# A mixture-of-experts kernel whose 46 expert tiles in two groups become 39 tiles in one group, run as two drained runs

**Profile.** One profiled execution on the slowest core, in us unless ns is written; L12 is line 12 of the kernel. 1 busy time (PEld: TensorE's weight loads), 2 busy tenths in 40 slices (PEclk: granted clock), 3 DMA queues, 4 the chain that ended last, 5 costly groups with the idle time before them and its releaser, 6 DMA issues.

```text
span 264.8 us, 5558 instructions
## 1 busy us (share of the span) xinstructions
PE 235.4 (89%) x1649; PEld 185.3 (70%) x1649; DVE 168.1 (63%) x522; ACT 135.3 (51%) x310; POOL 140.3 (53%) x175
## 2 busy tenths in 40 slices
PE   7798989999999999899568999999999999999900
PEld 4586453565576546734557689999999999999800
DVE  3797958876776659678587146793446333367745
ACT  4338364433935762354442256656666656666420
POOL 3599426147588850037761735444477764445520
PEclk9999999999999999999997999999999999999965
DMA  7910891282334210002225226444453381797365
GB/s 225 347 53 2 309 311 39 82 300 74 88 119 120 85 37 0 2 20 99 102 99 160 99 87 195 122 120 121 123 168 108 108 274 66 255 352 251 136 200 182
DMA packets 25838, 37.35 MB, mean 141 GB/s; under 512 B 3498, under 2 KB 22955, under 8 KB 25715
## 3 DMA queue, kind: packets, MB, share of 16 engines
q1 hardware_dynamic: 21074, 19.91, 24.7%
q0 software_dynamic: 3744, 10.24, 10.7%
q10 hardware_dynamic: 992, 6.84, 7.5%
HBM read 24.64 MB, written 18.39 MB: 163 GB/s over the span
## 4 chain that ended last, share of the span: by engine, by line
PE 60%; issue 11%; DVE 10%; POOL 10%; ACT 4%; DMA 4%; ACTq 0%; POOLq 0%; DVEq 0%
PE pG L1325 12%; PE pA L1325 11%; PE pM L1325 9%; POOL y_rows L604 9%; PE pM L1393 4%; PE pA L1352 3%; PE pA L1431 3%; PE pA L1445 3%; PE pA L1451 2%; PE pA L1654 2%; ACT prob L689 2%; PE pA L1460 2%; PE pA L1686 2%; PE pA L1466 2%; DMA yc<-y_rows 1%
## 5 line engine op out<-in xcount | busy, mean ns | idle before, releaser
L604 POOL DMA_INDIRECT y_rows<-y_sb,dst_i x46 | 46.0, 1001 | 41.3 <-ACT y_sb L844 37.1
L1265 DVE TENSOR_TENSOR hT_lo<-pA,hT_hi 128x256 fp32r<-128x256 f32 x46 | 19.5, 425 | 43.1 <-ACT hT_hi L838 42.9
L925 DVE TENSOR_REDUCE mx<-pM 128x4 f32<-128x308 f32 x64 | 27.6, 473 | 15.5 <-PE pM L1393 14.9
L596 POOL DMA_INDIRECT slots<-z2a,pos_u x16 | 16.0, 1001 | 25.0 <-DVE pos_u L1163 20.5
L831 ACT ACTIVATE h_sb<-pM 128x256 f32<-128x256 f32 x46 | 17.7, 384 | 21.9 <-PE pM L1325 21.4
L1325 PE MATMUL pM<-win_hi,xT_hi 128*128 x92 | 26.2, 285 | 0.0
L1325 PE MATMUL pM<-win_lo,xT_hi 128*128 x92 | 26.1, 283 | 0.0
L1325 PE MATMUL pM<-win_hi,xT_lo 128*128 x92 | 26.0, 283 | 0.0
L844 ACT ACTIVATE y_sb<-pA 128x256 f32<-128x256 f32 x46 | 17.7, 384 | 16.1 <-PE pA L1325 16.1
L1325 PE MATMUL pA<-wout_hi,hT_lo 128*128 x92 | 25.9, 282 | 0.0
L1325 PE MATMUL pA<-wout_lo,hT_hi 128*128 x92 | 25.9, 281 | 0.0
(11 more groups left out here) (271 smaller groups left out, 653.9 us busy)
## 6 DMA issues: line engine op xcount, KB each, us to landing
xg<-slots SPq DMA_DIRECT2D x46, 128.5 KB, 2.3
slots<-in_empty ACTq DMA_DIRECT2D x1, 3983.5 KB, 14.8
x_sb<-in_x SPq DMA_DIRECT2D x4, 512.0 KB, 7.3
stage<-in_w_in SPq DMA_DIRECT2D x8, 256.0 KB, 2.7
stage<-in_w_out SPq DMA_DIRECT2D x8, 256.0 KB, 2.7
slots<-in_empty ACTq DMA_DIRECT2D x1, 1927.5 KB, 8.1
yc<-y_rows SPq DMA_DIRECT2D x6, 256.0 KB, 4.7
out<-x_sb SPq DMA_DIRECT2D x6, 256.0 KB, 2.2
```

Source lines behind the costliest of these rows:

```text
L596: pool.indirect_dma_start(out=slots[GROUP[s]], out_offset=bass.IndirectOffsetOnAxis(ap=pos_u[:, s, q:q + 1], axis=0), in_=z2[int(s > 0)][: ...
L604: pool.indirect_dma_start(out=y_rows[int(j >= JB)], out_offset=bass.IndirectOffsetOnAxis(ap=dst_i[:, j:j + 1], axis=0), in_=y_sb[:, j % YR ...
L925: nc.vector.tensor_reduce(dst[:, 2 * g:2 * g + 2, 2 * h:2 * h + 2], pM[:, g, 0:4 * KV].rearrange("p (r s n) -> p r s n", s=2, n=KV), AX_X, ...
L1265: nc.vector.tensor_tensor(hT_lo[:, j % 2, :], pS[:, 1, 0:D], hT_hi[:, j % 2, :].bitcast(F32), ALU.subtract).then_inc(h_lo, 1)
```

**Starting point.**

| | us |
|---|---|
| median of 3 runs | 268.22 |
| lowest and highest | 267.24, 268.35 |
| the profiled execution, its own time | 266.63 |
| its span in the profile | 264.8 |

**Reference program.**

```
x = x + tanh(g_xattn) * xattn(layernorm(x), ctx)
z = layernorm(x)                                  # 2048 tokens x 256
probs = softmax(z @ router_w); top_p, top_e = top_k(probs, 2)
for each of the 4096 (token, expert) pairs:
    y = gelu(z @ w_in[e] + b_in[e]) @ w_out[e] + b_out[e]
x = x + tanh(g_ffn) * sum over the token's two pairs of top_p * y
```

**Change tried.** All 4096 pairs become one group of at most 39 tiles (`ALL = (4096 - 8) // 128 + 8`). Places are handed out in four segments: full tiles of stage 0, the tiles that stage 0 opens, the tiles that stage 1 adds, the tiles that stage 2 adds. Since later tiles can hold rows of stage 2, SP waits for the rows of stages 1 and 2 before it loads tile 8. The tile loop runs on ACT, DVE and PE as two runs, tiles 0 to 7 with two drain steps, then tiles 8 to 38 from a new fill. `take_logits(3)`, `choose(2, ...)` on DVE and `ranks(2)` on PE move ahead of the loop, together with the new `room_left`; `count_third` and `place_pairs(2)` come behind step 0 of the first run, the list of experts behind steps 1 to 4. POOL sends all of stage 2 ahead of the first scatter.

```
-NT = [(PAIRS[n] - E) // P + E for n in range(2)]
-ALL = NT[0] + NT[1]
+ALL = (PAIRS - E) // P + E
+UPTO = [(SIZE[0] * P * TOPK - E) // P + E, ((SIZE[0] + SIZE[1]) * P * TOPK - E) // P + E, ALL]
-SEGS = 3 * E
+SEGS = 4 * E
-XRING = 14
+XRING = 12
-YC_AT = JB + 9
-COMBINE_AT = JB + 7
+YC_AT = UPTO[0] + 9
+COMBINE_AT = UPTO[0] + 7
-AFTER = {
-    "experts_1": 2, "take": 6, "choose_0": 7, "choose_1": 8,
-    "ranks": 9, "count": 9, "place": 10, "experts": 11, "gates": 22,
-}
+RUNS = [(0, PACK), (PACK, ALL)]
+AFTER = {"count": 0, "place": 0, "experts_1": 1, "gates": 16}
...
                 if j == PACK:
                     rows_sent(1)
-                if j == JB:
                     rows_sent(2)
...
-                if j >= YC_AT:
-                    sp.wait_ge(xT_ps, j - YC_AT + JB + 5)
+                if YC_AT <= j < YC_AT + SIZE[0] // 2:
+                    sp.wait_ge(xT_ps, j - YC_AT + UPTO[0] + 5)
                     load_outputs(j - YC_AT)
                 load_slots(j)
+            outputs_there(1)
+            for u in range(SIZE[0] // 2, GT[0] // 2):
+                load_outputs(u)
             for u in range(GT[0] // 2):
                 store(u)
-            outputs_there(1)
+            outputs_there(2)
...
             send_stage(0)
             send_stage(1)
-            for j in range(HOLD):
-                scatter(j)
-            number_rows(2, 0, 0)
-            number_rows(2, 0, 1)
-            for i in range(TOPK * SIZE[2]):
...
-            for j in range(HOLD + TOPK * SIZE[2], ALL):
+            send_stage(2)
+            for j in range(ALL):
                 scatter(j)
...
-                    act.dma_start(slots[b], a["empty"][0:NT[b] * P, :]).then_inc(s_fill[b], 16)
+                    rows = slice(b * ALL * P // 2, (b + 1) * ALL * P // 2)
+                    act.dma_start(slots[rows, :], a["empty"][rows, :]).then_inc(s_fill[b], 16)
...
+            def room_left():
+
+                new = seg[:, 2 * E:3 * E]
+                nc.vector.tensor_tensor(lead2[:], starts[:, 2 * E:3 * E], nt[:, E:2 * E], ALU.subtract)
+                link(nc.vector.tensor_tensor(last2[:], ends[:, 2 * E:3 * E], ends[:, E:2 * E], ALU.subtract))
+                link(nc.vector.tensor_tensor(lead2[:], lead2[:], lead[:], ALU.subtract))
+                nc.vector.scalar_tensor_tensor(out=last2[:], in0=new, scalar=0.5, in1=last2[:],
+                                               op0=ALU.is_ge, op1=ALU.mult)
+                link(nc.vector.scalar_tensor_tensor(out=lead2[:], in0=new, scalar=0.5, in1=lead2[:],
+                                                    op0=ALU.is_ge, op1=ALU.mult))
+                nc.vector.tensor_tensor(last2[:], last2[:], ends[:, E:2 * E], ALU.add)
+                link(nc.vector.tensor_tensor(lead2[:], lead2[:], lead[:], ALU.add))
+                nc.vector.tensor_scalar(limit[:, 2 * E:3 * E], last2[:], float(P), None, ALU.mult)
+                link(nc.vector.scalar_tensor_tensor(out=up[:, 1, :], in0=lead2[:], scalar=float(P), in1=tot2[:],
+                                                    op0=ALU.mult, op1=ALU.add))
...
             def count_third():
 
+                link(nc.vector.tensor_tensor(tot3[:], tot2[:], count(2), ALU.add))
+                ceil_tiles(tot3[:], 0)
+                link(nc.vector.tensor_tensor(seg[:, 3 * E:SEGS], nt[:, 0:E], nt[:, 2 * E:3 * E], ALU.subtract))
                 segments(SEGS)
...
             place_pairs(1)
+            room_left()
+            take_logits(3)
+            choose(2, 0)
+            choose(2, 1)
...
-            for j in range(ALL + 2):
-                if 1 <= j <= ALL:
+            for j, (j0, j1) in [(j, run) for run in RUNS for j in range(run[0], run[1] + 2)]:
+                if j == j0:
+                    x_low(j)
+                    x_low(j + 1)
+                if j0 + 1 <= j <= j1:
                     h_low(j - 1)
-                if j + 2 < ALL:
+                if j + 2 < j1:
                     x_low(j + 2)
...
                 if j == AFTER["count"]:
                     count_third()
                 if j == AFTER["place"]:
                     place_pairs(2)
+                if AFTER["experts_1"] <= j < AFTER["experts_1"] + 4:
+                    experts(1, (j - AFTER["experts_1"],))
...
             keep_busy(pA[:, 3, :], w_hi[0], 16)
+            ranks(2)
...
+            for j, (j0, j1) in [(j, run) for run in RUNS for j in range(run[0], run[1] + 2)]:
+                if j == j0:
+                    if j == PACK:
+                        keep_busy(pG[:, 0, :], w_hi[0], 6)
+                    transpose_x(j)
+                    keep_busy(pG[:, 0, :], w_hi[0], 3)
+                    transpose_x(j + 1)
+                    keep_busy(pG[:, 0, :], w_hi[0], 2)
+                if j < j1:
+                    if j in (0, PACK):
+                        pe.wait_ge(ex_ready, j // PACK + 1)
...
```

More of the change, by code:

```diff
@@ L272, in build @@
         pR = [pM, pS, pG]
-        slots = [nc.dram_tensor(f"slots{n}", [NT[n] * P, W], F32, kind="Internal").ap() for n in range(2)]
-        y_rows = [nc.dram_tensor(f"y_rows{n}", [PAIRS[0] + NT[n] * P, D], F32, kind="Internal").ap()
-                  for n in range(2)]
+        slots = nc.dram_tensor("slots", [ALL * P, W], F32, kind="Internal").ap()
+        y_rows = nc.dram_tensor("y_rows", [PAIRS + ALL * P, D], F32, kind="Internal").ap()
         s_x = [sem(f"s_x{b}") for b in range(BLOCKS)]
@@ L596, in send @@
                 pool.indirect_dma_start(
-                    out=slots[GROUP[s]], out_offset=bass.IndirectOffsetOnAxis(ap=pos_u[:, s, q:q + 1], axis=0),
+                    out=slots, out_offset=bass.IndirectOffsetOnAxis(ap=pos_u[:, s, q:q + 1], axis=0),
                     in_=z2[int(s > 0)][:, STAGES[s][0] % HT + t, :], in_offset=None,
@@ L604, in scatter @@
                 pool.indirect_dma_start(
-                    out=y_rows[int(j >= JB)], out_offset=bass.IndirectOffsetOnAxis(ap=dst_i[:, j:j + 1], axis=0),
+                    out=y_rows, out_offset=bass.IndirectOffsetOnAxis(ap=dst_i[:, j:j + 1], axis=0),
                     in_=y_sb[:, j % YRING, :], in_offset=None,
@@ L1117, in count_first @@
                 segments(2 * E)
-                nc.vector.tensor_scalar(limit[:], ends[:, 0:2 * E], float(P), None, ALU.mult)
+                nc.vector.tensor_scalar(limit[:, both], ends[:, both], float(P), None, ALU.mult)
                 link(nc.vector.tensor_tensor(lead[:], starts[:, E:2 * E], nt[:, 0:E], ALU.subtract))
-                link(nc.vector.scalar_tensor_tensor(out=up[:], in0=lead[:], scalar=float(P), in1=total[:],
+                link(nc.vector.scalar_tensor_tensor(out=up[:, 0, :], in0=lead[:], scalar=float(P), in1=total[:],
                                                     op0=ALU.mult, op1=ALU.add))
@@ L1278, in combine @@
                 last.then_inc((combined, out_ready)[k], 1)
-            x_low(0)
-            x_low(1)
-            for j in range(ALL + 2):
-                if 1 <= j <= ALL:
+            for j, (j0, j1) in [(j, run) for run in RUNS for j in range(run[0], run[1] + 2)]:
+                if j == j0:
+                    x_low(j)
+                    x_low(j + 1)
+                if j0 + 1 <= j <= j1:
                     h_low(j - 1)
-                if j + 2 < ALL:
+                if j + 2 < j1:
                     x_low(j + 2)
-                if AFTER["experts_1"] <= j < AFTER["experts_1"] + 4:
-                    experts(1, (j - AFTER["experts_1"],))
-                if j == AFTER["take"]:
-                    take_logits(3)
-                if j == AFTER["choose_0"]:
-                    choose(2, 0)
-                if j == AFTER["choose_1"]:
-                    choose(2, 1)
                 if j == AFTER["count"]:
@@ L1305, in _ @@
                     gates_start(1)
-                if COMBINE_AT <= j:
+                if COMBINE_AT <= j < COMBINE_AT + SIZE[0]:
                     combine((j - COMBINE_AT) // 2, (j - COMBINE_AT) % 2)
-            for at in range(ALL + 2 - COMBINE_AT, GT[0]):
+            for at in range(SIZE[0], GT[0]):
                 combine(at // 2, at % 2)
```

139 lines of the change are left out of this document (59 added, 80 removed).

**After the run.** The kernel now needs 3.0% less time.

The changed kernel takes 260.04 us (median of 4 runs, 258.95 to 260.99), the kernel before 268.29 us beside it (4 runs, 267.24 to 268.73): a ratio of 0.9697, interval 0.9646 to 0.9747. 260.5 us had been forecast. The profiled execution took 260.5 us with a span of 258.7; that of before took 266.63 with 264.8. So the two profiles differ by 6.1 us and the two medians by 8.25: before, the profile was an execution faster than its median by 1.7 us, and after, one slower than it by 0.5.

The account below looks back on a forecast made before the run. PE alone was taken to set the loop's pace. Tile 8 7.3 us later, less 14.8 for tiles and 0.2 for routing, made -7.7: profile 266.63 to 258.9, median 260.5 us with 1.6 added; 8-in-10 range 258.5 to 263.8.

Parts of the forecast that it names:

- Tiles removed: Tile loop: 46 tiles become 39, seven at 2.11 us each, 14.8 us gained, and 0.2 us more for routing moved away.
- The list of experts: DVE, in the loop: three parts grow from 0.74 to at most 1.31 us; taken as 0, up to 0.5 us together.
- Start +0.3: Ahead of the loop: room_left, logits copy and choose on DVE move the first transpose from 149.02 to about 149.3 us.
- The hole: Behind step 0: PE idles while DVE places stage 2 (4.14 us); +2.5 us in all, bounds 0 and 4.2.
- Drain 12.9: End of the first run: seven steps from tile 0 to 7, 3 x 2.11 plus 6.55 us, 12.9 us.
- the two cases of the earlier trace rows: PE's clock before the change: it fell at 141.0 after 1.9 us idle, but not after 3.1 us idle up to 128.6.
- Refill 8.4 behind the second layer of tile 7: Start of the second run: filler 1.5, first transpose to first layer 2.6, then 4.3 us to tile 8's second layer.
- Data path 172.9 for the rows, PE at 174.6: Tile 8's rows, by places, sends and load, land at 172.9 us; PE wants them at 174.6, covered by 1.7 us.
- this rival: Start of the second run: stage 2's rows come late, up to 2.7 us, 263.2 us at most; chance 0.12.
- Tail 0, scatters 0: End of kernel: last combines stay covered, tail unchanged; scatters of tiles 0 to 4 wait until about 169 us, costing nothing.
- Slower than before: First run stays at the lower clock throughout, 13.7 us more, 274.2 us; chance 0.04; slower overall 0.05.
- the first rival: Clock falls behind step 0 or in the drain: 1.75 us for one fall, 3.5 for both, 262.2 to 264.0; chance 0.17.

Follow-up runs that it names:

- tiles_46: The changed kernel with seven more tiles that hold no pairs (46), all else as changed: 277.02 us, ratio 1.0357 against the kernel before.
- changed_third: The changed kernel measured a third time, no edit, on another run's chip: 260.48 us (6 runs), ratio 0.9722; its profiled execution is its fastest, 259.09 us.
- fill_hole_again: The changed kernel with eight more filler matmuls ahead of the second transpose of h, measured a second time: 260.22 us, ratio 0.9724 against the kernel before.
- split_routing: The changed kernel with stage 2's places behind step 1, its count still behind step 0, the list of experts one step later: 259.15 us, ratio 0.9689.
- combined: The changed kernel with room_left behind step 0, stage 2's places behind step 1 and no filler between the two runs of tiles: 260.19 us, ratio 0.9684.
- room_later: The changed kernel with room_left behind the low halves of tiles 0 and 1, not ahead of stage 2's choice: 260.12 us, ratio 0.9725.

**Why the prediction was right.**

The time came out 0.5 us under the forecast and in its range, by the mechanism that was forecast: seven tiles less, and a costlier start. By its own terms, in the view of PE's timeline (forecast starts less 0.25 us):

- *Tiles removed, with the 0.2 us of routing that moved: -15.0.* Measured -15.1, and tiles_46 gives the seven back. In the second run the steps are 2.08 to 2.11 us with a longer one now and then, as before. The list of experts cost nothing on PE's path, as taken, but 0.9 us on that of the data (below).
- *Start +0.3.* It was +0.78, and the mis-sized part lies ahead of the change: places of stage 1 ended at 145.50 in place of 144.49, after the fall at 129. `room_left` and `choose` took 0.5 us less than I had worked out (1.3 and 2.9 for 1.8 and 2.85). In changed_third the first transpose stood at 149.08.
- *The hole.* Routing on DVE 4.37 us for 4.14, end of the hole 159.42 for 158.8; tile 0 at 160.10 for 159.15. In changed_third 158.50 and 159.09. It ended with `hT_lo`, as said. The 2.5 us of the sum hold the 0.3 of the later start; by the sum's own numbers PE idles 2.2 us (158.8 less 156.33, less the 0.3 of shift) and not the 2.4 that the rivals speak of. It was 2.13.
- *Drain 12.9.* In the profiled execution 14.22, in changed_third 12.88, in fill_hole_again 12.80. The step that failed in the profiled execution is the choice between the two cases of the earlier trace rows: I gave the fall behind the hole 0.17, and it shows in four of the seven profiles that have this hole. It cost 1.34 us of drain and 0.1 between the end of the hole and tile 0, set against changed_third; the rival had 1.75 for one fall.
- *Refill 8.4 behind the second layer of tile 7.* From tile 7 to tile 8 8.84 and 8.85 us in the two profiles; 0.8 of second layer and 8.4 make 9.2. The clock held here. The six fillers cost 1.3 us, and the kernel without them isn't measurably slower or faster.
- *Data path 172.9 for the rows, PE at 174.6.* Sends 10.1 us in place of 9.2, SP's load 3.65 us behind the last send's start (173.05) in place of 2.7, PE at 176.63. The mis-sized term is the sends: their 0.9 us come from the list of experts (last section). The 3.65 is not typical: the profiles in the table have 3.5 to 3.75 three times and 2.6 to 3.0 nine times. The rows came in time because PE was late as well; where split_routing and combined have PE earlier and the sends later, they were late by 1.0 and 2.4 us. So this rival's place was right, and its cover thinner than I had it.
- *Tail 0, scatters 0.* 12.05 us for 12.3; the first scatter stands at 170.66 (forecast 169), and nothing waits for it.
- *Slower than before* didn't come near: after each fall the clock was back within 4 us, or 7 in the long ones at 128.

In sum tile 8 stands at 183.16 for 181.25 in the profiled execution: 0.5 us of that come from the start, 0.45 from between the first transpose and tile 0, 1.3 from the drain, and the refill gives 0.35 back. The last scatter stands at 246.65 for 244.8. So this profile is 1.6 us longer than the 258.9 of the sum and near the first rival's 258.9 + 1.75 = 260.65 us, though 0.5 of it is the later start and not the fall behind the hole. In changed_third tile 8 stands at 180.82, 0.4 us early, and the last scatter at 245.18, since its second run is 0.8 us longer than the sum had it (the wait for rows at 225.56 lies there); its 259.09 us are near 258.9 by these two misses together.

That the median of 260.04 us came so near the forecast of 260.5 is in part luck. The sum held no fall but the one at 141 that the profile of before has, and came out 1.6 us too short for the profiled execution; the 1.6 us from profile to median that were added to it hid this, since the median after lies 0.5 us below its profile and not 1.6 above. That offset may itself be in part a matter of the clock: before, on the chip of changed_third, 267.41 us at 0.978 and 270.32 at 0.965. Why 266.63 at 0.972 was quicker than all eleven of those is open.

So the weak step is to have weighed the clock as a rival beside the sum, where every profile here without added filler has at least one fall of it, that of before included.

The Trainium skill, page "TensorE: Matmul & The Clock Gate", section "Loop structure matters more than you think", holds that a loop with a long wait, there for a DMA, between its matmuls runs them cold. On this the runs come down on its side more than the trace of before did: with all three holes filled the clock stays at 1.00 from 120 to 182 us and the median falls by 2.3 us. Yet of holes almost alike some were followed by a fall and some were not: the clock was 0.55 behind one of 2.13 us and 1.00 behind one of 1.92.

**What to carry to other kernels.**

Ask of a profiled execution whether it is a typical one: here executions of one kernel lie up to 3.6 us apart, more than most terms of the sum, and profiles of one kernel differ in how many falls of the clock they have and where. Where PE must wait for another engine, look at all the holes of the neighbourhood together: here one filled alone gained nothing that can be measured, three gave 2.3 us. And before a wait is shortened, look at what stands ready behind it: with the places a step later PE ran into the rows of stage 2.

**What was not expected of the hardware.**

- Of the seven profiles with the hole, the four with 2.12 or 2.13 us have a fall behind it and the three with 1.92 to 2.02 have none; those three have a fall at 141 or 142 instead, which none of the four has. Which of the two goes with which cause is open: no run changed the length of the hole alone by so little. In fill_hole_again and split_routing, whose hole is filled or nearly gone, the fall ahead of the loop lasts 6.7 and 6.8 us (127.2 to 134.0 in split_routing) in place of 3.4 (129.2 to 132.6 in the changed kernel). Nor is it known whether the kernel before has a fall there in some executions: there is one profile of it.
- Two of the eight sends of stage 2 take 1.13 and 1.66 us in place of 0.96. Each starts while DVE works on the list (the instructions at 159.68 and 161.65, 1.20 us on 1024 elements of one partition) and ends 0.83 to 0.85 us after that instruction; so it is in every profile of the table but that of before. In tiles_46, where the list has 1280 elements, these instructions take 1.47 us, and the two sends take 1.40 and 1.93, again ending 0.84 us after them: 0.27 us more for 0.27 more. A send that starts beside the third part of the list (`TENSOR_REDUCE`, 164.97, also 1.20 us) keeps its 0.96. So POOL's sends were held up by the first two parts; together that is the 0.9 us by which eight sends take longer than stage 1's.
- The load of a tile from `slots` lands after 2.0, 2.7, 6.3 us (least, median, most) where it was 2.1, 2.3, 4.5. In the second run SP, before it loads the first results, waits for scattered rows (`outputs_there(0)`, at longest 11.6 us in the changed kernel, 2.7 before), and then loads of results and of tiles follow one another. In three profiles PE waits there for a tile's rows: 0.33 us in changed_third (225.56), 0.75 in room_later (231.81) and 0.29 in split_routing (231.48), and from tile 8 to the last scatter these take 64.36, 64.45 and 64.02 us where the others of 39 tiles take 63.3 to 63.5. No run moved that wait of SP.
